# Two attention layers of a 1x1-convolution network: first layer with stationary probabilities, output kept turned

### What does this kernel compute?

```python
# layer 0 (x: 8 x 128 x 1024, CI = 64)
phi = einsum('dc,bcn->bdn', w_phi, xf) + b_phi[:, None]
theta = einsum('dc,bcn->bnd', w_theta, xf) + b_theta
g = einsum('dc,bcn->bnd', w_g, xf) + b_g
attn = softmax(einsum('bnd,bdm->bnm', theta, phi), axis=-1)
y = einsum('bnm,bmd->bnd', attn, g)
x = einsum('cd,bnd->bcn', w_mask, y) + b_mask[:, None] + x
# layer 1 (Ck = 16)
q = w1b @ relu(w1a @ x + b1a) + b1b
k = w2b @ relu(w2a @ x + b2a) + b2b
S = softmax(einsum('bcn,bcm->bnm', q, k), axis=-1)
out = x + einsum('bcm,bnm->bcn', x, S)
```

### What does the change do?

In the first layer the mask weights are folded into the g weights (`fold`), so the values are 128 channels plus a column of ones. "values" now has probs stationary in both layers and gives the output with pixels on the partitions, with the denominator as column 129. VectorE multiplies by the reciprocal and adds a turned copy of x (loaded from a second input, with the mask bias added by GpSimd) into `v_val`; `turn` makes x1 with channels on the partitions for the convolution. The steps `den`, `norm`, `mask`, the sums of GpSimd and the turning back of the result are gone; the output leaves turned, and the host puts the axes back. Theta and phi come from one projection with 128 columns, and the first layer's maxima are taken on 65 rows. The last quarter (7) goes over all keys in one run, without weighing. The second layer begins with quarters 4, 5 and 6 on the first half of the keys. There are two banks for nat, two for the accumulators and two for the rest, where there were three, two and one.

```diff
+WARM_UP = 12
...
+RUNS_1 = [(4, 0), (5, 0), (6, 0), (4, 1), (5, 1), (6, 1), (7, 0)]
+RUNS = [(t, 0) for t in range(QUARTERS)] + RUNS_1
+RUN = {run: n for n, run in enumerate(RUNS)}
+WHOLE = 2 * QUARTERS - 1
...
+STEPS = [
+    ("st", 0, 0), "nat", "nat",
+    ("st", 0, 1), "g1", ("values", 0, 0), "nat", "nat", ("combine", 1, 0),
+    ("st", 0, 2), ("values", 0, 1), "nat", ("negmax", 1, 0),
+    ("st", 0, 3), ("values", 0, 2), "nat",
+    ("st", 1, 0), ("values", 0, 3), "nat",
+    ("st", 1, 1), ("values", 1, 0), ("turn", 0), "nat", ("combine", 2, 0),
+    ("st", 1, 2), ("values", 1, 1), ("conv", 0), "nat", ("negmax", 2, 0),
+    ("st", 1, 3), ("values", 1, 2), ("k", 0), ("q", 0), "nat",
+    ("st", 2, 0), ("values", 1, 3), "nat",
+    ("st", 2, 1), ("values", 2, 0), ("turn", 1), "nat", ("combine", 3, 0),
+    ("st", 2, 2), ("values", 2, 1), ("conv", 1),
+    ("st", 2, 3), ("negmax", 3, 0), ("values", 2, 2), ("k", 1), ("q", 1),
+    ("st", 3, 0), ("values", 2, 3), "nat",
+    ("st", 3, 1), ("values", 3, 0), "nat", ("combine", 4, 0), ("turn", 2),
+    ("st", 3, 2), ("values", 3, 1), ("conv", 2), "nat", ("negmax", 4, 0),
+    ("st", 3, 3), ("values", 3, 2), ("k", 2), ("q", 2), "nat", ("combine", 5, 0),
+    ("st", 4, 0), ("values", 3, 3), "nat",
+    ("st", 4, 1), "nat", ("combine", 6, 0), ("negmax", 5, 0), ("values", 4, 0), ("turn", 3),
+    ("st", 5, 0), ("values", 4, 1), ("conv", 3), ("negmax", 6, 0),
+    ("st", 5, 1), ("values", 5, 0), ("k", 3), ("q", 3),
+    ("st", 6, 0), ("values", 5, 1), "nat", "nat", ("combine", 4, 1),
+    ("st", 6, 1), ("values", 6, 0), "nat", ("negmax", 4, 1), "nat", ("combine", 5, 1),
+    ("st", 4, 2), ("values", 6, 1), "nat", "nat", ("combine", 6, 1),
+    ("st", 4, 3), ("negmax", 5, 1), ("values", 4, 2), "nat",
+    ("st", 5, 2), ("values", 4, 3), "nat", ("negmax", 6, 1),
+    ("st", 5, 3), "nat", ("values", 5, 2), "nat", ("combine", 7, 0), ("result", 4),
+    ("st", 6, 2), ("values", 5, 3),
+    ("st", 6, 3), ("negmax", 7, 0), ("values", 6, 2), ("result", 5),
+    ("st", 7, 0), ("values", 6, 3), ("result", 6),
+    ("st", 7, 1), ("values", 7, 0),
+    ("st", 7, 2), ("values", 7, 1),
+    ("st", 7, 3), ("values", 7, 2), ("values", 7, 3)]
...
-        nat = [pb(f"nat{n}") for n in range(3)]
+        nat = [pb(f"nat{n}") for n in range(2)]
         st = [pb(f"st{n}") for n in range(2)]
-        acc = pb("acc")
-        row = pb("row")
-        post = pb("post")
+        acc = [pb(f"acc{n}", (P, 2, QUART)) for n in range(2)]
+        post = [pb(f"post{n}") for n in range(2)]
...
+            def projection(h):
+                pe.wait_ge(x_loaded[h], 16)
+                mm(proj(h * HALF, (h + 1) * HALF), w_first[:, :W_FIRST], x_sb[:, half(h)],
+                   start=True, stop=True).then_inc(made["proj"], 1)
+            def fold():
+                ring = POST_RING["fold"]
+                pe.wait_ge(value_loaded, 16)
+                take(post_left[ring], (fold_ready, 1), (mask_bias_ready, 1))
+                mm(post[ring][:, 0:P], w_value[:, W_G:W_G + P], w_value[:, W_MASK:W_MASK + P], start=True, stop=True)
+                mm(post[ring][:, P:2 * P], bias(B_G, slice(0, VALUE_ROWS)).to_broadcast([VALUE_ROWS, P]),
+                   w_value[:, W_MASK:W_MASK + P], start=True, stop=True).then_inc(made["fold"], 1)
+            def g_values(h):
+                ring = POST_RING[f"g{h}"]
+                pe.wait_ge(fold_ready, 1)
+                take(post_left[ring], (g_ready, h + 1))
+                for i in range(CHUNKS // 2):
+                    last = mm(post[ring][:, chunk(i)], x_sb[:, chunk(h * CHUNKS // 2 + i)], w_gm[:, :], start=True, stop=True)
+                last.then_inc(made["g"], 1)
...
-                    queries, keys = theta, phi
+                    queries, keys = theta_max, phi_one
...
+                value = g_val if t < QUARTERS else v_val
+                for c in range(2):
                     for i in range(2):
-                        last = mm(acc[i * CI:(i + 1) * CI, :QUART], g_val[:, 2 * u + i, :], probs[t, u][:, i, :],
-                                  start=starts, stop=stops)
-                    if stops:
+                        clears = u == units[0] and i == 0 and (c == 0 or n == len(RUNS) - 1)
+                        last = mm(sums_of(n, c), probs[t, u][:, i, chunk(c)], value[:, 2 * u + i, :],
+                                  start=clears, stop=u == units[-1] and i == 1, skip_group_check=True)
+                    if u == units[-1]:
                         last.then_inc(acc_ready, 1)
-                    return
-                if RUN[t, h] == QUARTERS:
-                    take(row_left)
-                for c in range(2):
-                    if u == units[0] and RUN[t, h] > QUARTERS:
-                        pe.wait_ge(acc_copied, copied(RUN[t, h] - 1) + c + 1)
-                    for i in range(2):
-                        last = mm((acc, row)[c][:, :P + 1], probs[t, u][:, i, chunk(c)], v_val[:, 2 * u + i, :],
-                                  start=starts and i == 0, stop=stops and i == 1)
-                    if stops:
-                        last.then_inc(acc_ready, 1)
-            def denominators(t):
-                take(row_left, (rden_ready, t + 1))
-                if t == HASTY:
-                    pe.wait_ge(probs_ready, ST[t, UNITS - 1] + 1)
-                for i in range(2):
-                    if t == HASTY:
-                        for m in range(2):
-                            mm(row[:, i:i + 1], probs[t, UNITS - 1][:, m, chunk(i)], ones[:, 0:1], start=(m == 0), stop=False)
-                    pe.wait_ge(total_ready, t + 1)
-                    last = mm(row[:, i:i + 1], total[t][:, chunk(i)], ones[:, 0:1], start=t != HASTY, stop=True)
-                last.then_inc(den_ready, 1)
-            def spread_norm(t):
-                pe.wait_ge(rden_ready, t + 1)
-                take(row_left, (y_ready, t + 1))
-                for i in range(2):
-                    last = transpose(row[:, chunk(i)], rden[:, t, i:i + 1].to_broadcast([P, P]), ident[:, :])
-                last.then_inc(norm_spread, 1)
-            def back_to_channels(t):
-                n = t - QUARTERS
-                if n == QUARTERS - 1:
-                    pe.wait_ge(probs_ready, back_bank_used)
-                else:
-                    take(post_left, (res_ready, n + 1))
-                for i in range(2):
-                    if (t, i) == (2 * QUARTERS - 1, 1):
-                        pe.wait_ge(last_y_q_ready, 1)
-                    else:
-                        pe.wait_ge(y_q_ready, 2 * n + i + 1)
-                    last = transpose(back_bank(t)[:, chunk(i)], y_q[n][:, i, :], ident[:, :])
-                last.then_inc(back_ready, 1)
-            def mask(t):
-                pe.wait_ge(acc_copied, RUN[t, 0] + 1)
-                take(post_left, (mask_copied, t + 1))
-                mm(post[:, :QUART], w[:, W_MASK:W_MASK + P], acc_sb[t][:, :],
-                   start=True, stop=True).then_inc(made["mask"], 1)
+            def turn(t):
+                ring = POST_RING["turn", t]
+                take(post_left[ring], (x1_ready, t + 1))
+                for i in range(2):
+                    pe.wait_ge(x1t_ready, 2 * t + i + 1)
+                    last = transpose(post[ring][:, chunk(i)], v_val[:, 2 * t + i, :P], ident[:, :])
+                last.then_inc(made["turn"], 1)
...
+            def folded():
+                bank = post[POST_RING["fold"]]
+                act.wait_ge(made["fold"], 1)
+                copy(w_gm[:, :], bank[:, 0:P]).then_inc(fold_ready, 1)
+                copy(mask_bias[:, :], bank[:, P:2 * P]).then_inc(mask_bias_ready, 1)
+            def g_copied(h):
+                act.wait_ge(made["g"], h + 1)
+                copy(g_val[:, h * CHUNKS // 2:(h + 1) * CHUNKS // 2, :P],
+                     post[POST_RING[f"g{h}"]][:, :].rearrange("p (m c) -> p m c", c=P)).then_inc(g_ready, 1)
...
+            def close(t, u):
+                (t, h), units = run_of(t, u)
+                if (t, h) in COPIED and u == units[-1]:
+                    n = RUN[t, h]
+                    act.wait_ge(acc_ready, 2 * n + 2)
+                    copy(acc_q[t - QUARTERS][:, :, :], acc[n % 2][:, :, :P + 1]).then_inc(acc_copied, 1)
...
+            theta_high(0)
+            phi_with_one(1)
+            phi_high(0)
+            folded()
+            phi_high(1)
...
+            def finish(t):
+                sums = acc[RUN[t, 0] % 2]
+                dve.wait_ge(acc_ready, 2 * RUN[t, 0] + 2)
+                vec.reciprocal(rden[:, t, :], sums[:, :, P]).then_inc(rden_ready, 1)
+                dve.wait_ge(rden_ready, t + 1)
+                if t % 2 == 0:
+                    dve.wait_ge(xt_bias_ready, t // 2 + 1)
+                for i in range(2):
+                    vec.scalar_tensor_tensor(v_val[:, 2 * t + i, :P], sums[:, i, :P], rden[:, t, i:i + 1],
```

(126 more changed lines are left out.)

532 lines of the change are left out of this document (226 added, 306 removed).

### Where does the old version spend its time?

One profiled execution on the slowest core, in us unless ns is written; L12 is line 12 of the kernel. 1 busy time (PEld: TensorE's weight loads), 2 busy tenths in 40 slices (PEclk: granted clock), 3 DMA queues, 4 the chain that ended last, 5 costly groups with the idle time before them and its releaser, 6 DMA issues.

```text
span 80.6 us, 1375 instructions; the slowest of 8 cores (77.4 to 80.6 us)
## 1 busy us (share of the span) xinstructions
PE 72.4 (90%) x460; PEld 56.1 (70%) x460; DVE 45.7 (57%) x112; ACT 45.1 (56%) x103; POOL 20.8 (26%) x28
## 2 busy tenths in 40 slices
PE   4939979999999999999999997699989999999920
PEld 4925348856666756776766676398979999999910
DVE  0000269696276099838243878757656498961770
ACT  0702434727855626766864419887886484786310
POOL 5200000023756750675084000000532000415000
PEclk9999999999999999999999999999999999999999
DMA  0781000000000000000000000000000000012003
GB/s 0 163 264 47 0 0 0 0 0 0 0 8 0 0 0 0 0 0 4 8 0 0 4 0 0 0 0 0 0 8 0 0 0 0 0 65 72 1 4 127
DMA packets 1302, 1.56 MB, mean 19 GB/s; under 512 B 272, under 2 KB 912, under 8 KB 1296
## 3 DMA queue, kind: packets, MB, share of 16 engines
q1 hardware_dynamic: 864, 1.05, 4.0%
q10 hardware_dynamic: 432, 0.43, 2.1%
HBM read 0.96 MB, written 0.52 MB: 18 GB/s over the span
## 4 chain that ended last, share of the span: by engine, by line
PE 78%; ACT 7%; DMA 7%; DVE 4%; issue 2%
PE nat L340 11%; PE acc L399 11%; PE acc L412 9%; PE row L412 8%; DMA w<-w_dram 7%; PE st L374 5%; PE st L375 4%; PE st L378 4%; PE nat L349 4%; PE st L302 4%; PE post L302 3%; PE row L426 2%; PE post L454 2%; PE row L313 2%; ACT hid_f L515 2%; ACT hid L515 2%
## 5 line engine op out<-in xcount | busy, mean ns | idle before, releaser
L616 DVE TENSOR_REDUCE part_max<-nat 128x1 f32<-128x512 f32 x32 | 21.0, 685 | 8.0 <-PE nat L340 7.9
L520 ACT ACTIVATE probs<-st 128x512 f32<-128x512 f32 x32 | 19.0, 597 | 10.2 <-PE st L375 6.0
L770 POOL TENSOR_SCALAR first<-acc_q,factor 128x129 f32<-128x129 f32 x8 | 4.8, 615 | 26.1 <-ACT factor L545 26.1
L761 POOL TENSOR_TENSOR sums<-probs,probs 128x512 f32<-128x512 f32 x4 | 5.3, 1313 | 23.3 <-ACT probs L520 23.3
L399 PE MATMUL acc<-probs,g_val 128*64 128x256 f32 x64 | 10.4, 405 | 0.0
L412 PE MATMUL acc<-v_val,probs 128*128 128x129 f32 x64 | 9.9, 277 | 0.0
L412 PE MATMUL row<-v_val,probs 128*128 128x129 f32 x64 | 9.8, 275 | 0.0
L374 PE MATMUL st<-theta,phi 128*128 128x256 f32 x32 | 9.8, 326 | 0.0
L761 POOL TENSOR_TENSOR sums<-sums,probs 128x512 f32<-128x512 f32 x7 | 8.9, 1275 | 3.2 <-ACT probs L520 2.9
L412 PEld LDWEIGHTS acc<-v_val,probs 128*128 128x128 f32 x64 | 8.6, 190 | 0.1
L412 PEld LDWEIGHTS row<-v_val,probs 128*128 128x128 f32 x64 | 8.4, 192 | 0.0
(11 more groups left out here) (103 smaller groups left out, 106.1 us busy)
## 6 DMA issues: line engine op xcount, KB each, us to landing
x_sb<-x_dram SPq DMA_DIRECT2D x2, 256.0 KB, 5.4
out_dram<-res SPq DMA_DIRECT2D x4, 128.0 KB, 1.8
w<-w_dram ACTq DMA_DIRECT2D x1, 288.0 KB, 5.8
w<-w_dram ACTq DMA_DIRECT2D x1, 128.0 KB, 5.4
bias<-bias_dram ACTq DMA_DIRECT2D x1, 5.0 KB, 5.7
```

The costliest lines, as they stand in the source:

```text
L520: run(probs[t, u][:, :, :], st[n % 2][:, :].rearrange("p (m n) -> p m n", m=2), ACT.Exp).then_inc(probs_ready, 1)
L616: vec.reduce_max(part_max[:, layer, c, h:h + 1], nat[RING["nat", n]][:, :], AX.X, negate=False).then_inc(part_max_ready, 1)
L761: gp.tensor_tensor(sums[t, n][:, :, :], before[:, :, :], probs[t, n + 1][:, :, :], ALU.add).then_inc(pool_sums_ready, 1)
L770: gp.tensor_scalar(first[n][:, i, :], acc_q[n][:, 0, i, :], factor[:, n, 0, i:i + 1], None, ALU.mult).then_inc(first_ready, 1)
```

### What were the times without the change?

| what | value |
|---|---|
| time, median of 3 runs | 82.67 us (80.76 to 83.46) |
| the profiled execution: span of its slowest core, core 0 | 80.6 us |
| spans of the 8 cores | 77.4 to 80.6 us |
| granted TensorE clock, mean of each core | 0.992 to 1.000 |
| PE busy | 72.4 us (90%), 460 instructions |
| DVE busy | 45.7 us (57%), 112 instructions |
| ACT busy | 45.1 us (56%), 103 instructions |
| POOL busy | 20.8 us (26%), 28 instructions |
| denominator matmuls (L424, L426), in the list by form | 24 records, 3.6 us busy |
| row maxima (L616) | 32 of 685 ns |
| first load of weights (w, 288 KB) to its landing | 5.8 us |

### What happened to the run time?

The kernel now needs 8.4% less time.

| | before | after |
|---|---|---|
| time, median of 4 runs | 82.54 us (80.76 to 83.46) | 74.00 us (73.96 to 74.03) |
| span of the slowest core in the profiled execution | 80.6 us | 72.2 us |
| spans of the 8 cores | 77.4 to 80.6 us | 70.8 to 72.2 us |

The ratio is 0.916, with a 95% interval of 0.914 to 0.918; it sets the changed kernel against the quickest, undisturbed execution of before (80.76 us), while the medians give 74.00 / 82.54 = 0.897. The kernel after is not only faster but also closer together: its four executions lie within 0.07 us, those of before within 2.7 us.

The account below looks back on a forecast made before the run. TensorE, working in order, was taken to set the time (78% of the chain). Work 2 us less, start 2.2, waits 3 and end 1.2 made about 8 us off 82.67: 74.5 us, between 71.5 and 78.5.

Parts of the forecast that it names:

- Work of TensorE: First layer mostly: values products add 5.0 us; masks, denominators, spreads, some projection and second-layer turns go; about 2 us less.
- Waits: TensorE's waits on ScalarE and VectorE, mostly where second-layer hidden values, keys and queries are made: 3 us less.
- One reason given: Second layer: three quarters needing only the first half of the keys help cut waits; 3 us together with the shorter way.
- The other reason: Between the layers: a shorter way from values to x1 helps cut waits; 3 us together with the three quarters.
- The end: After the last product: weighing and turning back go, one reciprocal and one multiply-add remain; 1.2 us less.
- The start: First projection to first "st": fewer projections, theta and phi side by side, fewer g products ahead; 8.5 to 6.3 us.
- The way to the other side: Slower case: values add 5 us, nat products wait 0.4 us at 28 maxima, 11 us; kernel 85.5 us; slower, chance 0.03.

### Why was the prediction right, and where one step of it was wrong?

The forecast was 74.5 us, 8 less than before, and 74.0 came. The main cause is that TensorE, which works through its steps in order and sets the time, has less to do and less to wait for. From the first "st" to the start of the last values product (the stretch) it takes 5.4 us less on every core, 61.5 to 56.1 us, and from there to the end 1.5 less. Both hold work taken out and waits filled, and they make 6.9 us. By parts: the second layer gives 3.3 (1.8 by the last quarter over all keys, 1.6 by the new order of runs), the output that stays turned 0.9, and the first layer 2.7. The first layer's share is what remains between two kernels, not a run of its own. The rest of the 8.4 us between the profiled executions, 1.4, is the start of the slowest core; against the quickest executions of before (80.6 us) the start gives nothing.

- **Work of TensorE, forecast 2 us less.** Right in direction and about in size: in the stretch it fell from 54.3 to 51.8 us (54.8 to 51.7 by another yardstick for the typical interval). The values products of the first layer rose by the forecast amount (0.58 to 0.89 us a unit, sixteen units). Against this stand the denominators (2.8 us), the spread of their reciprocals (1.15; 0.9 was forecast) and the mask product (1.6). The price of such products is not their work alone: with denominators and spread taken out of the kernel before, TensorE's work fell by 3.9 us and the stretch by 2.4, as the mask product then waited for ScalarE's copy.
- **Waits, forecast 3 us less.** Right: 7.3 to 4.4 us (6.7 to 4.4 by the other yardstick). One reason given, that quarters which need only the first half of the keys fill the gap, was right as well, for about half of it: with the old order of runs put back (the last quarter in halves in both kernels), the waits rose from 5.1 to 6.5 us and the kernel took 77.3 us. Of the rest, 0.7 us belong to the last quarter. The other reason, the shorter way from values to x1, has 0.8 us left, and no run tests it alone.
- **The last quarter over all keys.** The forecast counted it only at the end. Doing that quarter in halves again cost 1.7 us. At the end it was 0.80, as the first half's sums have to be copied (0.38 us) and scaled by GpSimd (0.6 us, twice) ahead of the weighing; 0.96 came in the stretch, where the forecast had nothing.
- **The end, forecast 1.2 us less.** 1.5 were measured (4.43 to 2.92 us): 0.73 from the output kept turned, 0.80 from the last quarter.
- **The start, forecast 2.2 us less: this step failed.** It said that fewer projections and theta and phi prepared side by side would shorten the way from the first projection to the first "st" from 8.5 to 6.3 us. TensorE's pace doubles once near the start of each core (512-column records 853 ns apart, then 430). On cores that ran the projections at the full pace, the way is 6.81 us before and 6.46 after: 0.35 less, all of it in the projections (2.43 to 2.04), while the way from the first "nat" to the first "st" stayed at 4.4. The 8.5 us were those of the profiled core, whose six projection records ran at half of the pace and took 3.80 us. On the median core the first "st" even came 0.5 us later, at 12.80 instead of 12.26 us, since the warm-up of 12 products instead of 8 holds the projection back from 5.0 to 6.3 us. The 1.4 us of the slowest core (14.65 to 13.25) are for the most part the pace: from the first projection to the first "nat" it took 2.50 instead of 3.80 us, of which fewer projections explain 0.4 and the pace 0.9. Earlier loads had no part in it, as its projection began 0.14 us later. Nor is it shown that the smaller load helps at all: with the second load of weights held back in the kernel before, the median was 81.7 against 83.0 us, but the times (81.0 to 82.4) lie within those of before (80.6 to 83.5). With 8 warm-up products in the changed kernel, the time was 73.3 us, so that the longer warm-up costs 0.7.
- **The way to the other side, each maximum holding TensorE back at one of two banks, 11 us.** It didn't happen: the waits before "nat" products in the stretch are 0.9 us after and 0.8 before. The steps put values or "st" products between two of them, and VectorE's maxima (0.69 us each) run under those.

So part of the nearness of the total is luck: the start gave 0.8 us less than forecast on the slowest core of these two executions, and nothing against the quickest of before, while work, waits and end brought 0.7 more than the 6.2 forecast for them.

### What carries over to other kernels?

Where cores do the same work and don't talk to each other, look at all of them before putting a price on the start: here the stretch in the middle was the same to 0.08 us, the core that began last set the time, and the profiled core's 8.5 us from first projection to first "st" were 6.8 to 8.1 on the others. In a kernel that works in halves, try the last block whole: what joins its halves has nothing behind it to hide under (1.8 us here, 0.8 of it at the very end). Order the blocks so that independent products stand wherever new keys or maxima have to travel through ScalarE and VectorE.

### What did the runs show of the hardware?

- The pace of TensorE doubled once near the start of each core, at a moment of its own: at 4.0 to 7.2 us in the changed kernel, at 4.4 to 10.1 us in the kernel before. Records of 512 columns started 853 ns apart before it and 430 behind it, those of the warm-up 213 and then 111. Cores 7 and 1 of the changed kernel, the same 24 warm-up records, with the doubling inside them and behind them:

```profile
1.04 4.36 PE L440 MATMUL st<-warm 128*128 128x128 f32 x24 [1.04 <-DVE warm L670]
```

```profile
1.04 5.49 PE L440 MATMUL st<-warm 128*128 128x128 f32 x24 [1.04 <-DVE warm L670]
```

The view of windows shows a granted clock of 1.00 even while the pace was low. In the changed kernel with 8 warm-up products, core 1 (the stretch, its us, PE busy and records, granted clock, DMA share, GB/s):

```profile
4.97:8.01 3.04, 2.88 (x4) 1.00 0.24 32
```

- Five cores in all the profiles rose only at 9.3 to 10.7 us. On each, TensorE had sat idle for 0.5 to 2.0 us between the warm-up and the first projection, as the first weights came late. Idle time alone doesn't decide it: core 7 of the kernel before idled for 1.47 us and had risen at 4.83 us, as its warm-up ended. With 12 warm-up products no core rose later than 7.3 us, though the first weights landed at up to 6.4 us. This fits executions that lie closer together, but no run gave the longer warm-up to the kernel before, so it is not shown.
- Two products of 64 columns each, into the lower and the upper half of the accumulator, started 7 ns apart in the kernel before, and so did their loads of weights. A unit of four such records took 0.58 us, where the mask product, two records with the same 256 moving columns, took 0.43. The Trainium skill says in "TensorEngine Tiling (Array Packing)", section "Key Properties", that different tiles can load weights and multiply in parallel; the starts of this trace agree. Two products that fill 128 columns with a moving side of 129 take 0.45 us for half of a unit's queries, so giving the pairs up cost 5 us of TensorE.
- Without waits on other cores, the start of a core scatters by 3 us: 11.5 to 14.65 us to the first "st" in one execution of the kernel before. The first weights (128 KB, issued at 0.72 us) landed at 4.1 to 6.3 us there, with 933 KB of loads issued on each core by 1.7 us, and those of the changed kernel (68 KB) at 4.4 to 6.0 us, with 645 KB.
